# One fused GNN and mixture-of-experts layer on one core: the neighbour sum as plain fp32 matmuls instead of three split terms

## The chip, the cores and the metric

The kernel runs on one core of one Trainium2 chip. The metric is the device time of one execution in microseconds (us), from the runs' own timing. Lower is better. Before the change the median of 3 runs is 2040.68 us (2038.07 to 2040.87).

## What is computed

128 graphs of 128 nodes with 256 features each. One layer is a graph network step followed by a mixture of 8 experts, each with a residual:

```python
def gnn(x, adj, eps, W1, b1, rms_w, W2, b2):        # x is already layer-normed
    agg = eps * x + einsum('bnm,bmd->bnd', adj, x)   # the neighbour sum
    h = einsum('bnd,dh->bnh', agg, W1) + b1          # H = 1024
    h = silu(h * rsqrt(mean(h**2) + 1e-6) * rms_w)
    return einsum('bnh,hd->bnd', h, W2) + b2

x = x + gnn(layernorm(x), adj, ...)
t = layernorm(x)                                     # 16384 tokens
probs = softmax(t @ router_w.T); top 2, renormalised
x = x + t + sum over the 2 chosen experts of weight * (gelu(t @ w1[e] + b1[e]) @ w2[e] + b2[e])
```

## The kernel before

The 128 graphs go through in 32 groups of 4 (`GB = 4`, `NG = 32`), so that a group has 512 tokens, one PSUM bank wide. All five engines run hand-written instruction streams with semaphores; nothing is scheduled by a compiler, so the code's order is the order on each engine. A loop over iterations `it` carries three groups at once on each engine's `body(it)`: group g = it is in the GNN's two weight matmuls, group n = it + 1 has its adjacency transposed, its neighbour sum and its mean square made, and group q = it - 1 gets its second layer norm and its router logits. From iteration 9 on the blocks of the experts (256 tokens of one expert each, `plan.run`) follow at the end of each body; an iteration with 4 blocks or more is called a burst. After group 31 only expert blocks and their combination are left, from about 1630 us on.

Numbers are kept in fp32 quality by splitting. An operand is stored as a high part in the type fp32r and a low part, which is the rest, and the helper `three` makes three fp32r matmuls: high by high, high by low, low by high (L1209 to L1211). Weights, the neighbour sum, activations and expert inputs all go this way. Only the transposes, the router logits (L1348), the column sums (L1324), the broadcast of the RMS factor (L1357) and the setup's products (L1446, L1450) are plain fp32 matmuls, with no split.

What the change touches, for group n:

- TensorE transposes the 4 adjacency tiles into bank X0 (`adjacency`, L1292). ScalarE copies the bank to `adjT_hi` (L730), VectorE subtracts to get `adjT_lo` (L1045).
- VectorE makes the layer norm `xn` (L1070). ScalarE copies it to `xn_hi` (L743), VectorE subtracts to get `xn_lo` (L1085).
- TensorE makes the neighbour sum, transposed, in `aggregate(c)` for the two halves c of the features: 4 graphs by 3 terms = 12 matmuls into bank X[c], 24 in all. Half 0 stands between `project(4)` and `project(5)`, half 1 between `project(5)` and `project(6)`.
- ScalarE copies bank X[c] to `agg` (L713). VectorE casts `agg` to `agg_hi` (L1124) and subtracts to get `agg_lo` (L1126). Between the halves VectorE also makes the first layer norm's statistics of group n + 1 (`row_stats`, L960 to L965).
- TensorE waits for the second `agg_lo` and makes `gram_rows`, 9 matmuls of 512 columns with a Gram matrix of W1 (into X0, then X1), from which VectorE (`square_form`, L989) and TensorE (`sum_squares`, L1324) get the mean square of the hidden layer before the hidden layer itself is made. In a burst `gram_rows` follows `project(7)`, in other iterations it stands between `project(6)` and `project(7)`.

On VectorE the casts come behind `low(7)` (L1026, the low part of the last activation tile), and in late iterations behind two `combine` steps (L834, L837), which wait for rows that GpSimd gathers from HBM by indirect DMA.

Of the kernel before, what the change touches and what calls it, by code (L numbers as in the profile page):

```python
# [5 lines left out]
F32 = mybir.dt.float32  # L6
# [167 lines left out]
def gnn_moe_kernel(nc, x, adj, eps, W1, b1, rms_w, W2, b2, router_w, w1, eb1, w2, eb2, out):  # L174
# [24 lines left out]
    with ExitStack() as ctx:  # L199
# [36 lines left out]
        xn_hi, xn_lo = sb("xn_hi", [P, GB, D], F32R), sb("xn_lo", [P, GB, D], F32R)  # L236
        adjT_hi, adjT_lo = sb("adjT_hi", [P, GB, N], F32R), sb("adjT_lo", [P, GB, N], F32R)
# [88 lines left out]
        for name in ["rb", "adj_hi", "silu", "act_hi", "xn_hi", "xT_sb", "agg_sb", "gelu", "gelu_hi", "bT_hi", "tanh",  # L326
                     "W_hi", "W1T_a"]:
            sem(name)
        for name in ["ones", "cols", "gram", "W_lo", "W1T_v", "epsI", "diag", "x2", "st1", "ag1", "ve1", "st2n", "ag2", "ve2", "updown", "res",
                     "xn", "xn2", "y", "act_lo", "adj_lo", "xn_lo", "agg_hi", "agg_lo", "P", "ms1", "ms2",  # L330
                     "lg", "ra", "rc", "gelu_lo", "bT_lo", "yb", "part", "part2", "sum"]:
            sem(name)
# [332 lines left out]
        def _(act):  # L665
# [31 lines left out]
            def body(it):  # L697
# [13 lines left out]
                def copy_agg(c):  # L711
                    act.wait_ge(S["agg"], K(n, c))
                    act.activation(agg[:, c, :], X[c][:, :], ACT.Copy).then_inc(S["agg_sb"], 1)  # L713
# [12 lines left out]
                if nxt:  # L726
# [3 lines left out]
                    act.activation(adjT_hi[:, :, :].rearrange("p b n -> p (b n)"), X[0][:, :], ACT.Copy).then_inc(S["adj_hi"], 1)  # L730
# [8 lines left out]
                if nxt:  # L739
                    act.wait_ge(S["xn"], GB * (n + 1))  # L740
                    if n >= 1:
                        act.wait_ge(S["agg"], K(n - 1, KC - 1))
                    act.activation(xn_hi[:, :, :], xn[:, :, :], ACT.Copy).then_inc(S["xn_hi"], 1)  # L743
# [58 lines left out]
        def _(dve):  # L802
# [183 lines left out]
            def square_form(n):  # L986
                for c in range(KC):
                    dve.wait_ge(S["V"], K(n, c))
                    dve.scalar_tensor_tensor(out=quad[:, c, :], in0=X[c][:, :], scalar=c2_col[:, c:c + 1], in1=agg[:, c, :],  # L989
# [17 lines left out]
            def body(it):  # L1007
# [35 lines left out]
                if nxt:  # L1043
                    dve.wait_ge(S["adj_hi"], n + 1)
                    dve.tensor_tensor(adjT_lo[:, :, :].rearrange("p b n -> p (b n)"), X[0][:, :],  # L1045
                                      adjT_hi[:, :, :].rearrange("p b n -> p (b n)").bitcast(F32), ALU.subtract).then_inc(S["adj_lo"], 1)
# [36 lines left out]
                if nxt:  # L1083
                    dve.wait_ge(S["xn_hi"], n + 1)
                    dve.tensor_tensor(xn_lo[:, :, :], xn[:, :, :], xn_hi[:, :, :].bitcast(F32), ALU.subtract).then_inc(S["xn_lo"], 1)  # L1085
# [32 lines left out]
                if nxt:  # L1118
                    for c in range(KC):
                        dve.wait_ge(S["agg_sb"], K(n, c))  # L1120
                        if n >= 1 and c == 0:
                            dve.wait_ge(S["hid"], J(n - 1, NJ - 1))
                            dve.wait_ge(S["V"], 2 * n)
                        dve.tensor_copy(agg_hi[:, c, :], agg[:, c, :]).then_inc(S["agg_hi"], 1)  # L1124
                        dve.wait_ge(S["agg_hi"], K(n, c))
                        dve.tensor_tensor(agg_lo[:, c, :], agg[:, c, :], agg_hi[:, c, :].bitcast(F32), ALU.subtract).then_inc(S["agg_lo"], 1)  # L1126
# [80 lines left out]
        def _(pe):  # L1207
# [42 lines left out]
            def body(it):  # L1250
# [44 lines left out]
                def aggregate(c):  # L1295
                    if c == 0:
                        pe.wait_ge(S["xn_lo"], n + 1)
                        pe.wait_ge(S["adj_lo"], n + 1)
# [8 lines left out]
                    for b in range(GB):  # L1307
                        mm = three(X[c][:, b * N:(b + 1) * N], xn_hi[:, b, cs], xn_lo[:, b, cs], adjT_hi[:, b, :], adjT_lo[:, b, :], True, True)
                    mm.then_inc(S["agg"], 1)

                def gram_rows(c):
                    if c == 0:
                        pe.wait_ge(S["agg_lo"], K(n, KC - 1))
# [183 lines left out]
```

## Time and profile before

| | |
|---|---|
| median of 3 runs | 2040.68 us (2038.07 to 2040.87) |
| the profiled execution, its time | 2041.02 us |
| its span, first to last instruction | 2039.3 us |
| mean granted TensorE clock | 0.941 of full speed |
| TensorE matmul busy | 1746.8 us (86%) |
| TensorE weight load busy | 1585.7 us (78%) |
| VectorE busy | 1385.0 us (68%) |
| ScalarE busy | 900.2 us (44%) |
| GpSimd busy | 752.2 us (37%) |

How to read the rows below: times are microseconds from the start of the span, "mean ns" is the mean duration of one instruction, and a bracket behind an instruction gives how long its engine was idle before it and what ended that. PE is TensorE's matmul, PEld its weight load (a plain fp32 matmul leaves two records of each, a split term one), DVE is VectorE, ACT ScalarE, POOL GpSimd. Matmul records overlap, so that the pace of a stream is the distance from start to start and not the duration of one record. Tile names are those of the code, with buffer numbers left out: X is a PSUM bank, and `xn<-X,c_col,agg` is `square_form`.

### The profile page before, as it was taken

How to read it: one execution, taken by the hardware profiler on the slowest of the kernel's cores; microseconds unless marked ns; L12 is line 12 of the kernel's file. 1: busy time of each engine (PE TensorE's matmuls, PEld its weight loads, DVE VectorE, ACT ScalarE, POOL GpSimd, SP SyncE). 2: the span in 40 equal slices, each digit the busy share in tenths (PEclk: the TensorE clock that was granted, in tenths of full speed). 3: DMA queues.
4: the chain of work that ended last, by engine and by line, in shares of the span. 5: the costliest groups of instructions: out<-in, count | busy, mean ns of one | idle time of the engine just before them, and what ended most of it. 6: DMA issues, size and time to landing. Idle time of an engine off the chain costs nothing. (4 is left out here: it accounts for less than half of the span.)

```text
span 2039.3 us, 34882 instructions
## 1 busy us (share of the span) xinstructions
PE 1746.8 (86%) x12007; PEld 1585.7 (78%) x12007; DVE 1385.0 (68%) x3047; ACT 900.2 (44%) x1489; POOL 752.2 (37%) x689
## 2 busy tenths in 40 slices
PE   5989898879999999999889999899999996478860
PEld 4767777768998888888878888888888886467760
DVE  3777677766777767777777777787777776265453
ACT  1444343335554545554444555444455553244430
POOL 1221121661111652333476222266422237472246
PEclk7998999999999999999999999999999998698995
DMA  5343523344333556444566544555644467698886
GB/s 194 108 172 135 174 90 103 131 146 151 112 135 126 180 174 196 161 130 152 192 231 211 161 136 139 174 173 205 224 148 151 135 215 268 212 295 263 274 289 193
DMA packets 233488, 359.77 MB, mean 176 GB/s; under 512 B 20528, under 2 KB 185312, under 8 KB 233184
## 3 DMA queue, kind: packets, MB, share of 16 engines
q1 hardware_dynamic: 208496, 290.37, 43.1%
q0 software_dynamic: 24576, 67.14, 9.9%
q8 instruction: 96, 1.57, 0.3%
q14 instruction: 80, 0.66, 0.1%
q10 hardware_dynamic: 240, 0.03, 0.0%
HBM read 344.88 MB, written 154.14 MB: 245 GB/s over the span
## 5 line engine op out<-in xcount | busy, mean ns | idle before, releaser
L614 POOL DMA_INDIRECT late<-ys,slot x256 | 261.1, 1020 | 193.5 <-issue 88.1
L1209 PE MATMUL O<-W_hi,act_hi 128*128 128x256 f32 x1024 | 305.8, 299 | 13.8 <-DVE act_lo L1026 13.4
L600 POOL DMA_INDIRECT xs<-late,slot x256 | 259.1, 1012 | 126.5 <-issue 74.1
L1210 PE MATMUL O<-W_lo,act_hi 128*128 128x256 f32 x1024 | 292.5, 286 | 0.0
L1211 PE MATMUL O<-W_hi,act_lo 128*128 128x256 f32 x1024 | 292.1, 285 | 0.0
L774 ACT ACTIVATE gelu<-F,b_of 128x256 f32<-128x256 f32 x340 | 142.9, 471 | 333.5 <-PE F L1211 302.1
L1026 DVE TENSOR_TENSOR act_lo<-y,act_hi 128x512 fp32r<-128x512 f32 x256 | 189.2, 739 | 132.3 <-ACT act_hi L709 130.2
L1144 DVE TENSOR_TENSOR gelu_lo<-gelu,gelu_hi 128x512 fp32r<-128x512 f32 x170 | 117.4, 691 | 202.9 <-ACT gelu_hi L779 202.7
L1209 PE MATMUL F<-bT_hi,w_in 128*128 128x256 f32 x680 | 216.8, 319 | 42.9 <-DMA w_in<-w1d 42.2
L703 ACT ACTIVATE y<-y,cols 128x512 f32<-128x512 f32 x256 | 184.0, 719 | 149.5 <-DVE y L1021 148.7
L1209 PE MATMUL A<-agg_hi,W_hi 128*128 128x512 f32 x512 | 218.0, 426 | 27.5 <-DVE y L1021 26.0
L1209 PEld LDWEIGHTS O<-W_hi,act_hi 128*128 128x128 f32 x1024 | 199.4, 195 | 23.9 <-DVE act_lo L1026 20.6
L639 POOL TENSOR_TENSOR rrms<-ms,neg_half 128x4 f32<-128x4 f32 x32 | 36.6, 1142 | 476.5 <-DVE ms L998 476.5
L1211 PE MATMUL A<-agg_hi,W_lo 128*128 128x512 f32 x512 | 206.2, 403 | 0.0
L1210 PE MATMUL A<-agg_lo,W_hi 128*128 128x512 f32 x512 | 206.0, 402 | 0.0
L1210 PEld LDWEIGHTS O<-W_lo,act_hi 128*128 128x128 f32 x1024 | 200.7, 196 | 3.3
L1021 DVE SCALAR_TENSOR_TENSOR y<-A,cols,rb 128x512 f32<-128x512 f32 x256 | 189.4, 743 | 18.7 <-PE A L1211 9.5
L1211 PEld LDWEIGHTS O<-W_hi,act_lo 128*128 128x128 f32 x1024 | 200.0, 195 | 0.0
L1211 PE MATMUL F<-bT_hi,w_in 128*128 128x256 f32 x680 | 197.0, 290 | 0.0
L1210 PE MATMUL F<-bT_lo,w_in 128*128 128x256 f32 x680 | 196.7, 289 | 0.0
L1209 PE MATMUL A<-w_in,gelu_hi 128*128 128x256 f32 x588 | 171.9, 292 | 23.5 <-issue 15.1
L1209 PEld LDWEIGHTS F<-bT_hi,w_in 128*128 128x128 f32 x680 | 134.6, 198 | 53.2 <-DMA w_in<-w1d 46.3
(173 smaller groups left out, 4346.8 us busy)
## 6 DMA issues: line engine op xcount, KB each, us to landing
w_in<-w1d SPq DMA_DIRECT2D x170, 512.0 KB
w_in<-w2d SPq DMA_DIRECT2D x170, 512.0 KB
xb<-xs SPq DMA_DIRECT2D x170, 256.0 KB, 3.6
ys<-late SPq DMA_DIRECT2D x170, 256.0 KB, 3.6
b_in<-b2d SPq DMA_DIRECT2D x170, 128.0 KB
x_in<-in_x_dram SPq DMA_DIRECT2D x32, 512.0 KB, 5.6
xn2d<-xn SPq DMA_DIRECT2D x32, 512.0 KB, 3.1
x2d<-x SPq DMA_DIRECT2D x32, 512.0 KB, 3.4
```

The lines of the kernel that those rows point to most:

```text
L600: pool.indirect_dma_start(xs_dram[c % 2], bass.IndirectOffsetOnAxis(ap=slot[:, c % 3, t, k:k + 1], axis=0), xst[:, g % 3, b, :], None).the ...
L614: pool.indirect_dma_start(yg[:, u % 4, k, :], None, ys_dram[c % 2], bass.IndirectOffsetOnAxis(ap=slot[:, c % 3, (g - g0) * GB + b, k:k + 1 ...
L639: pool.tensor_tensor(rrms[:, :], ms[:, 1, :], neg_half[:, :], ALU.pow).then_inc(S["powr"], 1)
L703: act.activation(y[:, J(g, j) % NA, :], y[:, J(g, j) % NA, :], ACT.Silu, scale=rms_w_col[:, j:j + 1]).then_inc(S["silu"], 1)
L774: act.activation(gelu[:, f, :], F[1][:, f * BS:(f + 1) * BS], ACT.Gelu, bias=b1_of[:, f, plan.row_of(m):plan.row_of(m) + 1]).then_inc(S["g ...
L1021: dve.scalar_tensor_tensor(out=y[:, J(g, j) % NA, :], in0=A[j % 2][:, :], scalar=b1_col[:, j:j + 1], in1=rb[:, :], op0=ALU.add, op1=ALU.mu ...
L1026: dve.tensor_tensor(act_lo[:, J(g, j) % NA, :], y[:, J(g, j) % NA, :], act_hi[:, J(g, j) % NA, :].bitcast(F32), ALU.subtract).then_inc(S[" ...
L1144: dve.tensor_tensor(gelu_lo[:, m % 2, :, :], gelu[:, :, :], gelu_hi[:, m % 2, :, :].bitcast(F32), ALU.subtract).then_inc(S["gelu_lo"], 1)
L1209: pe.matmul(dst, hi, m_hi, start=start, stop=False, skip_group_check=True)
L1210: pe.matmul(dst, hi, m_lo, start=False, stop=False, skip_group_check=True)
L1211: return pe.matmul(dst, lo, m_hi, start=False, stop=stop, skip_group_check=True)
```

## The change

The neighbour sum is made of plain fp32 matmuls. The splits of `xn` and of the transposed adjacency are gone, on ScalarE and on VectorE. The sum's high part is written by ScalarE from the bank and no longer by VectorE from `agg`; the low part is subtracted from the bank; the fp32 copy `agg`, which only `square_form` still reads, is made by ScalarE after the low part. `gram_rows` and `square_form` wait for that copy too.

```diff
@@ ScalarE
                 def copy_agg(c):
                     act.wait_ge(S["agg"], K(n, c))
+                    act.activation(agg_hi[:, c, :], X[c][:, :], ACT.Copy).then_inc(S["agg_hi"], 1)
+
+                    act.wait_ge(S["agg_lo"], K(n, c))
                     act.activation(agg[:, c, :], X[c][:, :], ACT.Copy).then_inc(S["agg_sb"], 1)
...
-                    act.activation(adjT_hi[:, :, :].rearrange("p b n -> p (b n)"), X[0][:, :], ACT.Copy).then_inc(S["adj_hi"], 1)
+                    act.activation(adjT[:, :, :].rearrange("p b n -> p (b n)"), X[0][:, :], ACT.Copy).then_inc(S["adj_sb"], 1)
...
-                if nxt:
-                    act.wait_ge(S["xn"], GB * (n + 1))
-                    if n >= 1:
-                        act.wait_ge(S["agg"], K(n - 1, KC - 1))
-                    act.activation(xn_hi[:, :, :], xn[:, :, :], ACT.Copy).then_inc(S["xn_hi"], 1)
@@ VectorE
                     dve.wait_ge(S["V"], K(n, c))
+                    dve.wait_ge(S["agg_sb"], K(n, c))
...
-                if nxt:
-                    dve.wait_ge(S["adj_hi"], n + 1)
-                    dve.tensor_tensor(adjT_lo[:, :, :].rearrange("p b n -> p (b n)"), X[0][:, :],
-                                      adjT_hi[:, :, :].rearrange("p b n -> p (b n)").bitcast(F32), ALU.subtract).then_inc(S["adj_lo"], 1)
...
-                if nxt:
-                    dve.wait_ge(S["xn_hi"], n + 1)
-                    dve.tensor_tensor(xn_lo[:, :, :], xn[:, :, :], xn_hi[:, :, :].bitcast(F32), ALU.subtract).then_inc(S["xn_lo"], 1)
...
-                        dve.wait_ge(S["agg_sb"], K(n, c))
-                        if n >= 1 and c == 0:
-                            dve.wait_ge(S["hid"], J(n - 1, NJ - 1))
-                            dve.wait_ge(S["V"], 2 * n)
-                        dve.tensor_copy(agg_hi[:, c, :], agg[:, c, :]).then_inc(S["agg_hi"], 1)
                         dve.wait_ge(S["agg_hi"], K(n, c))
-                        dve.tensor_tensor(agg_lo[:, c, :], agg[:, c, :], agg_hi[:, c, :].bitcast(F32), ALU.subtract).then_inc(S["agg_lo"], 1)
+                        dve.tensor_tensor(agg_lo[:, c, :], X[c][:, :], agg_hi[:, c, :].bitcast(F32), ALU.subtract).then_inc(S["agg_lo"], 1)
@@ TensorE
                     if c == 0:
-                        pe.wait_ge(S["xn_lo"], n + 1)
-                        pe.wait_ge(S["adj_lo"], n + 1)
+                        pe.wait_ge(S["xn"], GB * (n + 1))
+                        pe.wait_ge(S["adj_sb"], n + 1)
...
                     for b in range(GB):
-                        mm = three(X[c][:, b * N:(b + 1) * N], xn_hi[:, b, cs], xn_lo[:, b, cs], adjT_hi[:, b, :], adjT_lo[:, b, :], True, True)
+                        mm = pe.matmul(X[c][:, b * N:(b + 1) * N], xn[:, b, cs], adjT[:, b, :], start=True, stop=True, skip_group_check=True)
                     mm.then_inc(S["agg"], 1)
...
                         pe.wait_ge(S["agg_lo"], K(n, KC - 1))
+                        pe.wait_ge(S["agg_sb"], K(n, 0))
...
                     else:
+                        pe.wait_ge(S["agg_sb"], K(n, 1))
...
-                            pe.wait_ge(S["adj_lo"], n + 1)
+                            pe.wait_ge(S["adj_sb"], n + 1)
```

VectorE's queue around the neighbour sum of group 3 (iteration 2), first before the change and then with it, where the same steps have other line numbers:

```order
L1026 TENSOR_TENSOR act_lo<-y,act_hi 128x512 x2
L1124 CAST agg_hi<-agg 128x512
L1126 TENSOR_TENSOR agg_lo<-agg,agg_hi 128x512
L960 BN_STATS stats<-x_in 128x6 x4
L963 BN_AGGR mean_var<-stats 128x2 x4
L965 TENSOR_SCALAR var_eps<-mean_var 128x4
L1124 CAST agg_hi<-agg 128x512
L1126 TENSOR_TENSOR agg_lo<-agg,agg_hi 128x512
L989 SCALAR_TENSOR_TENSOR xn<-X,c_col,agg 128x512 x2
```

```order
L1024 TENSOR_TENSOR act_lo<-y,act_hi 128x512 x2
L1112 TENSOR_TENSOR agg_lo<-X,agg_hi 128x512
L957 BN_STATS stats<-x_in 128x6 x4
L960 BN_AGGR mean_var<-stats 128x2 x4
L962 TENSOR_SCALAR var_eps<-mean_var 128x4
L1112 TENSOR_TENSOR agg_lo<-X,agg_hi 128x512
L987 SCALAR_TENSOR_TENSOR xn<-X,c_col,agg 128x512 x2
```

The two casts have left VectorE's queue; the subtractions keep their places on both sides of the statistics, and read the bank.

ScalarE's queue at the same place, before and with the change:

```order
L709 ACTIVATE act_hi<-y 128x512
L713 ACTIVATE agg<-X 128x512 x2
L689 ACTIVATE w_in<-late 128x512 x4
L695 ACTIVATE rb<-X 128x512
L703 ACTIVATE y<-y,cols 128x512
```

```order
L708 ACTIVATE act_hi<-y 128x512
L712 ACTIVATE agg_hi<-X 128x512
L715 ACTIVATE agg<-X 128x512
L712 ACTIVATE agg_hi<-X 128x512
L715 ACTIVATE agg<-X 128x512
L688 ACTIVATE w_in<-late 128x512 x4
```

ScalarE now reads each bank twice, and the second half's high part stands behind the first half's copy, which waits for VectorE.

## Rows read from the trace of the kernel before

**Rows 1.** The page: TensorE's and VectorE's busy time over the span.
```profile
PE 1746.8 (86%) x12007; PEld 1585.7 (78%) x12007; DVE 1385.0 (68%) x3047; ACT 900.2 (44%) x1489; POOL 752.2 (37%) x689
```

**Rows 2.** Busy time by stretch: us, each engine's busy time (instructions), TensorE's clock, DMA.
```profile
60.00:400.00 340.00, 298.92 (x1862) 256.15 (x1861) 249.92 (x573) 135.30 (x215) 78.77 (x59) 0.96 0.39 132
400.00:1630.00 1230.00, 1150.42 (x8075) 1049.09 (x8073) 898.24 (x1971) 611.78 (x997) 464.25 (x412) 0.98 0.50 165
```

**Rows 3.** TensorE's waits, 60 to 400 us, then 400 to 1630: total, times, longest.
```profile
PE X L1209 <- DVE agg_lo L1126: 10.4, 8, 3.8
...
PE X L1209 <- DVE agg_lo L1126: 26.8, 17, 3.0
```

**Rows 4.** TensorE, timeline: half 0 of group 19's sum, and the matmul behind it.
```profile
940.11 0.22 PE L1209 MATMUL X<-adjT_hi,xn_hi 128*128 128x128 f32 x1
...
941.39 0.33 PE L1209 MATMUL O<-W_hi,act_hi 128*128 128x256 f32 x1
```

**Rows 5.** TensorE, timelines: the setup's plain fp32 products, full clock and half.
```profile
20.30 3.07 PE L1446 MATMUL X<-late 128*128 128x128 f32 x26
...
16.74 2.98 PE L1446 MATMUL X<-late 128*128 128x128 f32 x13
```

**Rows 6.** VectorE, timeline of group 13 (a routing iteration), and TensorE's next matmul.
```profile
604.21 1.22 DVE L1085 TENSOR_TENSOR xn_lo<-xn,xn_hi 128x1024 fp32r<-128x1024 f32 x1
...
614.33 0.41 DVE L1124 CAST agg_hi<-agg 128x512 fp32r<-128x512 f32 x1
614.78 0.69 DVE L1126 TENSOR_TENSOR agg_lo<-agg,agg_hi 128x512 fp32r<-128x512 f32 x1
615.39 1.40 DVE L960 BATCH_NORM_STATS2 stats<-x_in 128x6 f32<-128x256 f32 x4
...
617.31 0.42 DVE L1124 CAST agg_hi<-agg 128x512 fp32r<-128x512 f32 x1
617.77 0.69 DVE L1126 TENSOR_TENSOR agg_lo<-agg,agg_hi 128x512 fp32r<-128x512 f32 x1
...
618.52 0.50 PE L1209 MATMUL X<-agg_hi,G_hi 128*128 128x512 f32 x1 [2.37 <-DVE agg_lo L1126]
```

**Rows 7.** Group 4, timelines of VectorE and TensorE.
```profile
200.13 0.43 DVE L1124 CAST agg_hi<-agg 128x512 fp32r<-128x512 f32 x1 [0.51 <-ACT agg L713]
...
204.34 0.50 PE L1209 MATMUL X<-agg_hi,G_hi 128*128 128x512 f32 x1 [0.69 <-DVE agg_lo L1126]
```

**Rows 8.** Group 11, timelines of VectorE and TensorE.
```profile
513.01 0.69 DVE L1126 TENSOR_TENSOR agg_lo<-agg,agg_hi 128x512 fp32r<-128x512 f32 x1
...
514.27 0.39 PE L1209 MATMUL X<-agg_hi,G_hi 128*128 128x512 f32 x1
```

**Rows 9.** Group 28, timeline of VectorE.
```profile
1455.44 0.48 DVE L834 SCALAR_TENSOR_TENSOR late<-late,weight 128x256 f32<-128x256 f32 x1 [1.06 <-DMA late<-ys,slot]
...
1456.36 0.69 DVE L1026 TENSOR_TENSOR act_lo<-y,act_hi 128x512 fp32r<-128x512 f32 x1
```

**Rows 10.** Group 0, timelines of VectorE and TensorE.
```profile
34.16 2.38 DVE L1085 TENSOR_TENSOR xn_lo<-xn,xn_hi 128x1024 fp32r<-128x1024 f32 x1 [1.12 <-ACT xn_hi L743]
...
36.60 0.47 PE L1209 MATMUL X<-adjT_hi,xn_hi 128*128 128x128 f32 x1 [6.21 <-DVE xn_lo L1085]
```

**Rows 11.** All groups by line: the subtraction for the adjacency, ScalarE's copy of the bank.
```profile
L1045 DVE TENSOR_TENSOR adjT_lo<-X,adjT_hi 128x512 fp32r<-128x512 f32 x32 | 21.9, 685 | 1.8 <-ACT adjT_hi L730 1.8
...
L713 ACT ACTIVATE agg<-X 128x512 f32<-128x512 f32 x64 | 38.2, 597 | 73.5 <-PE X L1211 73.5
```

**Rows 12.** Group 10, timeline of TensorE: a block's rows arrive late.
```profile
453.15 0.85 PE L1219 MATMUL F<-ident,xb 128*128 128x128 f32 x4 [3.91 <-DMA xb<-xs]
```

**Rows 13.** ScalarE, timeline behind group 19's copies: the next work.
```profile
953.86 0.84 ACT L774 ACTIVATE gelu<-F,b_of 128x256 f32<-128x256 f32 x2 [7.62 <-PE F L1211]
```

**Rows 14.** Busy time by stretch: the Gram matmuls of group 21 and of group 13.
```profile
1064.41:1068.17 3.76, 3.75 (x9) 2.98 (x10) 0.75 (x1) 0.00 (x0) 2.84 (x3) 0.55 0.30 105
618.52:620.85 2.33, 2.33 (x11) 1.95 (x12) 0.64 (x1) 0.00 (x0) 0.00 (x0) 1.00 0.03 7
```

More of the change, by code:

```diff
@@ L235, in gnn_moe_kernel @@
         quad = xn[:, :, :].rearrange("p b d -> p (b d)").rearrange("p (k t) -> p k t", k=KC)
-        xn_hi, xn_lo = sb("xn_hi", [P, GB, D], F32R), sb("xn_lo", [P, GB, D], F32R)
-        adjT_hi, adjT_lo = sb("adjT_hi", [P, GB, N], F32R), sb("adjT_lo", [P, GB, N], F32R)
+        adjT = sb("adjT", [P, GB, N])
         agg = sb("agg", [P, KC, T])
@@ L325, in gnn_moe_kernel @@
             sem(name)
-        for name in ["rb", "adj_hi", "silu", "act_hi", "xn_hi", "xT_sb", "agg_sb", "gelu", "gelu_hi", "bT_hi", "tanh",
+        for name in ["rb", "adj_sb", "silu", "act_hi", "xT_sb", "agg_hi", "agg_sb", "gelu", "gelu_hi", "bT_hi", "tanh",
                      "W_hi", "W1T_a"]:
@@ L329, in gnn_moe_kernel @@
         for name in ["ones", "cols", "gram", "W_lo", "W1T_v", "epsI", "diag", "x2", "st1", "ag1", "ve1", "st2n", "ag2", "ve2", "updown", "res",
-                     "xn", "xn2", "y", "act_lo", "adj_lo", "xn_lo", "agg_hi", "agg_lo", "P", "ms1", "ms2",
+                     "xn", "xn2", "y", "act_lo", "agg_lo", "P", "ms1", "ms2",
                      "lg", "ra", "rc", "gelu_lo", "bT_lo", "yb", "part", "part2", "sum"]:
```

## The prediction

> **What bounds the kernel now.** I read the page first, then the busy time by stretch, then TensorE's waits, and last the timelines of single groups. The page puts TensorE ahead of every other engine, 86% busy against VectorE's 68% [rows 1]. By stretch, the part in which groups are processed is TensorE's: 1150 of 1230 us are busy between 400 and 1630 us, at a clock of 0.98 [rows 2]. So time that leaves TensorE's queue there leaves the kernel, if TensorE doesn't just wait longer for somebody else. The waits name the one place where the change meets such a wait: the first Gram matmul waits for VectorE's second `agg_lo`, 8 times for 10.4 us before 400 us and 17 times for 26.8 us after it [rows 3]; the other 7 of the 32 are group 0 (before 60 us) and six that do not wait at all. Therefore each group has to be counted as the smaller of two gains: what TensorE's queue gets shorter by, plus the wait that stood there, and what the chain through ScalarE and VectorE to the second `agg_lo` gets shorter by.
>
> **TensorE's part.** Half a neighbour sum takes 941.39 - 940.11 = 1.28 us for 12 matmuls, 107 ns each [rows 4], so a group takes 2.56 us. The new matmul, plain fp32, 128 by 128 by 128, is in the trace: the setup makes 24 of exactly this shape. Each leaves two records, and 26 records take (3.07 - 0.275) / 25 = 0.112 us each from start to start at full clock (0.275 us is the length of the last one), and (2.98 - 0.42) / 12 = 0.213 us at the half clock [rows 5]. Eight matmuls are 16 records, 16 x 0.112 = 1.79 us. TensorE saves 2.56 - 1.79 = 0.77 us a group, half of it in each half of the sum.
>
> This row must be weighed against a rule. The Trainium skill (FP8 and Floating Point Precision, section TensorE Precision Notes) says that true fp32 takes four passes through the array; three split terms are three passes, so by the count of passes the change is a loss. The setup's row prices the whole matmul, passes and all, at 0.22 us against 0.32 us for three split terms here, so the sum goes by the row.
>
> **The chain to the second `agg_lo`.** VectorE's casts cost 614.78 - 614.33 = 0.45 us and 617.77 - 617.31 = 0.46 us of its queue, one on either side of 1.92 us of statistics [rows 6]. ScalarE's copy, 0.6 us [rows 11], stood ahead of the first cast; now the high part stands there at the same price. The chain loses both casts, 0.9 us. New in it is the second high part: it waits on ScalarE for the first `agg_lo` and the first copy, 0.6 + 0.6 us = 1.2 us, beside VectorE's 1.92 us of statistics, so it costs nothing while those are there. The last group has none: two casts (0.9 us) go and 1.2 us come, plus a semaphore's hop, 0.4 us worse. The subtraction out of the bank I price as the one of the adjacency, which reads a bank: 0.685 us [rows 11] against 0.69 [rows 6], nothing.
>
> The removed `xn_lo` (1.2 us) stands earlier in VectorE's queue. What it brings reaches the Gram matmuls only where VectorE does not wait between the two places. That is so in the groups whose iteration also routes a chunk and has no late gather, 7, 13 and 25: between `xn_lo` and the cast of group 13 VectorE is busy without a pause [rows 6]. Elsewhere VectorE waits for TensorE's last hidden tile, ScalarE's `act_hi` or, late, for gathered rows right ahead of its `low(7)` [rows 9], and the 1.2 us become a longer wait. `adjT_lo` (0.69 us) is swallowed the same way everywhere but in group 0.
>
> **The sum, by kind of group.**
> - Group 0: the prologue has nothing beside it. `adjT_lo` 0.6, the wait for `xn_hi` 1.12 and `xn_lo` 2.38 us go [rows 10, 11], 4.1 us; its first half runs at half clock, 4 fewer records by 0.213 = 0.85 us; casts 0.9. Together 5.9 us. TensorE waits 6.21 us there [rows 10], so it can follow.
> - Groups 1 to 6: TensorE waits 0.7 us, and the cast itself waits for ScalarE's copy, which waits for half 0 [rows 7]. The chain starts 0.39 us earlier and loses 0.9: 1.3 us; TensorE's own bound is 0.77 + 0.69 = 1.46. 6 x 1.3 = 7.8.
> - Groups 11, 12, 15, 17 and 30: no wait; `agg_lo` is done when or before TensorE comes, at 513.70 for 514.27 in group 11 [rows 8]. 5 x 0.77 = 3.9.
> - Groups 7, 13, 25: waits of 2.4 us and more; chain 0.9 + 1.2 = 2.1. 3 x 2.06 = 6.2.
> - Groups 8, 14, 16, 18 to 24 and 26 to 29, 14 of them: the chain behind `low(7)` decides, 14 x 0.9 = 12.6.
> - Group 31: 0.4 lost. Group 9, whose queue is slowed by a shared stretch: 0.4. Group 10: TensorE stands 3.91 us for a block's rows from HBM [rows 12] between the sum and the Gram matmuls; 0.
>
> 5.9 + 7.8 + 3.9 + 6.2 + 12.6 - 0.4 + 0.4 + 0 = 36.4 us.
>
> **What I cost at nothing.** ScalarE's `agg` copy of half 1 now ends some 0.7 us after the second `agg_lo`; the third Gram product, which waits for it, starts 1.4 us after the first (two thirds of 2.33 us would be 1.5) [rows 14]. ScalarE's next work comes after 7.62 us of idleness [rows 13], of which the later copy takes about 6. Where a block's transposes are read first (some 11 iterations), its high part now stands behind the copy, and VectorE's `square_form` comes up to 1 us later; the first expert block or `project(7)` lies over that. With that cover gone it would be 11 us in all. ScalarE gains a copy of 0.6 us a half and loses `xn_hi`. What follows the Gram matmuls is TensorE's queue again, so an earlier start moves everything behind it, and the tail after 1630 us is only moved.
>
> The profiled execution took 2041.02 us, 0.3 above the median. 2041.0 - 36.4 = 2004.6; against the median I say **2004 us**.
>
> **The rivals.**
> 1. Only TensorE's shortening arrives, because the chain of copies gets no shorter (the new hop to ScalarE and back costs what the casts did): 32 x 0.77 = 24.6 us, 2016 us. For it: two engines now alternate on a bank four times. Against: 1.92 us of statistics cover the hop. 15%.
> 2. `xn_lo` counts everywhere VectorE is behind. Each of the 14 groups gets the smaller of its wait + 0.77 and 2.06, on average 1.8 us, 25.6 in all instead of 12.6, and two groups' half-clock Gram matmuls, which follow a wait of 2.4 us, run at full clock, 3 us. With 1 us more in the early groups: 53 us, 1987 us. Against: the pauses ahead of `low(7)` [rows 9]. 12%.
> 3. The rule of passes, as a mechanism here: each plain matmul is four passes at a split term's pace, 4 x 0.107 = 0.43 us, 3.44 us a group, 0.88 more than now. Groups whose Gram matmul waits for VectorE hide part or all and keep up to 0.9 of the chain; the others lose up to 0.88. Summed over the same kinds that leaves about 9 us of gain, 2031 us. This is what the Trainium skill's four passes (the page above) would mean; the setup's two records of 0.112 us speak against it. 4%.
> 4. Slower: TensorE's granted clock falls to 1.2 GHz over the sum and the Gram matmuls. The sum's 16 records then take 16 x (0.213 - 0.112) = 1.6 us more [rows 5], and the Gram matmuls 3.76 us instead of 2.33 at 2.4 GHz [rows 14], 1.4 more: 3.0 us a group. It cancels the gain from 36.4 / 3.0 = 12 groups on; in half of the groups it costs 48 us, 2052 us. For it: the level does fall now and then, the mean of 0.96 and 0.98 [rows 2] being 8% of 340 and 4% of 1230 us, 76 us, at half clock, and group 21's Gram matmuls are among them. Against: in the setup the clock rose while only these plain matmuls ran [rows 5]. 4%.
>
> **How the numbers follow.** The forecast's own case has 62%, with 1996 to 2012 as its range: 14 groups by up to 0.4 us more, group 0 by up to 3 us less if its next loads haven't landed, and the Gram matmuls of four or so groups more or fewer at half clock, 1.4 us each. 3% are left for no change at all, other than these. The range of 1990 to 2019 takes in rival 1 and part of rival 2. Faster by over 0.2% (4 us, about what a measurement of this kernel can tell from none): forecast, rivals 1, 2 and 3, 0.92. Within 0.2%: 0.03. Slower: 0.05, rival 4 and mishaps of its kind.
>
> **What would show it.** The sum's matmuls: 16 records a group, 0.112 us apart, about 0.9 us a half. VectorE's time from the first `agg_lo` to the end of the second: 1.92 + 0.6 + 0.69 = 3.2 us, against 3.7 with a cast between. TensorE's wait for `agg_lo`: in groups 1 to 6 down to about 0.2 us, in groups like 11 still none, in groups like 28 about the same as before (TensorE comes 0.77 and VectorE 0.9 us earlier). Group 0's sum starts near 32.5 us instead of 36.6. Wrong it would be if records stand 0.2 us apart at full clock, if VectorE waits for ScalarE's second high part, or if the clock between 400 and 1630 us falls below 0.96.

## The result, and the profile after

The changed kernel takes 1975.82 us (1971.91 to 1977.92, 4 runs) where the kernel before, on the same chip, takes 2040.16 (2038.07 to 2040.87, 4 runs): a ratio of 0.9684, 95% interval 0.9667 to 0.9701. It is faster by 64 us. The forecast was 36, and the range ended at 1990, so the prediction was wrong: right in direction, far too small in size.

The profiled execution took 1971.91 us, its span is 1970.2. The page's busy times, for [rows 1]:

```profile
PE 1695.7 (86%) x11751; PEld 1546.5 (78%) x11751; DVE 1343.4 (68%) x2919; ACT 908.8 (46%) x1521; POOL 751.6 (38%) x689
```

TensorE is busy 51 us less, of which the sum's own records are 27 us (95.9 to 69.1); VectorE has 42 us less. The shares of both stand where they were, since the span shrank with them. The same two stretches as in [rows 2], with the same columns:

```profile
60.00:400.00 340.00, 303.32 (x1926) 261.74 (x1925) 249.08 (x580) 143.33 (x233) 104.00 (x84) 0.97 0.44 148
400.00:1630.00 1230.00, 1151.11 (x8153) 1056.62 (x8153) 901.66 (x1945) 641.35 (x1060) 465.99 (x415) 0.98 0.52 171
```

TensorE is as busy as before and its clock no lower. Its waits, from 60 to 400 us and then from 400 to 1566 (total us, times, longest), answer to [rows 3]:

```profile
PE A L1195 <- DVE y L1019: 12.9, 13, 1.1
...
PE X L1195 <- DVE agg_lo L1112: 7.9, 9, 3.3
...
PE O L1195 <- DVE act_lo L1024: 22.9, 20, 2.6
PE X L1195 <- DVE agg_lo L1112: 22.2, 18, 1.5
```

The wait for `agg_lo` is 30.1 us where it was 37.2, hardly less than before. Now the timelines of group 19, first TensorE with both halves of the sum and the matmul behind each, for [rows 4]:

```profile
886.64 1.05 PE L1294 MATMUL X<-adjT,xn 128*128 128x128 f32 x8
887.45 0.36 PE L1195 MATMUL O<-W_hi,act_hi 128*128 128x256 f32 x1
...
888.94 1.06 PE L1294 MATMUL X<-adjT,xn 128*128 128x128 f32 x8
889.97 0.39 PE L1195 MATMUL O<-W_hi,act_hi 128*128 128x256 f32 x1
```

Then VectorE, from the last activation tile's low part on:

```profile
892.85 0.73 DVE L1024 TENSOR_TENSOR act_lo<-y,act_hi 128x512 fp32r<-128x512 f32 x1
893.50 0.68 DVE L1112 TENSOR_TENSOR agg_lo<-X,agg_hi 128x512 fp32r<-128x512 f32 x1
894.10 1.40 DVE L957 BATCH_NORM_STATS2 stats<-x_in 128x6 f32<-128x256 f32 x4
...
896.02 0.68 DVE L1112 TENSOR_TENSOR agg_lo<-X,agg_hi 128x512 fp32r<-128x512 f32 x1
```

Eight records stand (1.06 - 0.275) / 7 = 0.112 us apart, the price of [rows 5]. From its start to that of the next matmul half 0 takes 887.45 - 886.64 = 0.81 us, as most halves do, for 1.29 in most before: 0.48 us less a half, 0.96 a group, where 0.77 was forecast. The second low part ends 896.70 - 893.50 = 3.20 us after the first one starts, as forecast. But the first one starts at 893.50, six microseconds after half 0 was done (887.45), and directly behind `low(7)` with no pause: VectorE is late, and no matmul made earlier helps there.

Where the 69 us of span went, cut at the first transpose of each group: 9.0 us before group 1's (group 0's sum starts at 29.30 for 36.60), 55.0 in the 30 periods from group 1 to 30, 5.1 in the tail. The 30 periods, added up by what TensorE does in them:

```
hidden(6) and the logits, waits included   -24
project(3), hidden(7), project(4)          -29
the two halves of the sum                  -21 at their place
hidden(4)                                   -6
from the sum to the next transpose         +22
the rest                                    +4
```

The two first lines are 53 us at places that the prediction never priced, and the last stretch, where it looked for the gain of the chain, became longer. The logits' line in group 11: ScalarE before, and TensorE's logits.

```profile
498.36 1.06 ACT L743 ACTIVATE xn_hi<-xn 128x1024 fp32r<-128x1024 f32 x1 [2.05 <-DVE xn L1070]
499.33 0.71 ACT L703 ACTIVATE y<-y,cols 128x512 f32<-128x512 f32 x1
500.06 0.63 ACT L709 ACTIVATE act_hi<-y 128x512 fp32r<-128x512 f32 x1
500.60 0.58 ACT L719 ACTIVATE xT<-X 128x512 f32<-128x512 f32 x1
...
501.23 0.95 PE L1348 MATMUL X<-cols,xT 128*128 128x8 f32 x7 [0.54 <-ACT xT L719]
```

The same place after:

```profile
461.44 0.71 ACT L702 ACTIVATE y<-y,cols 128x512 f32<-128x512 f32 x1
462.18 0.63 ACT L708 ACTIVATE act_hi<-y 128x512 fp32r<-128x512 f32 x1
462.85 0.60 ACT L721 ACTIVATE xT<-X 128x512 f32<-128x512 f32 x1
...
465.75 0.95 PE L1336 MATMUL X<-cols,xT 128*128 128x8 f32 x8
```

The copy `xn_hi` waits 2.05 us for VectorE's layer norm, and behind it stand `silu(3)`, `high(3)` and the copy of `xT` for which TensorE waits 0.54 us, in each of 29 groups. Then TensorE ran part of its next matmuls at the lower level of its clock, 1.2 GHz, in 14 of these groups (granted clock from `project(3)` to the sum 0.57 to 0.86); behind the same logits after the change it did so in none (1.00 in all 29). The 6 matmuls of `hidden(7)` while group 4's sum is next, by stretch (columns as above; the granted clock is the third number from the end), before and then after:

```profile
193.15:195.88 2.73, 2.73 (x7) 2.15 (x8) 1.99 (x4) 2.66 (x4) 0.00 (x0) 0.50 0.10 39
```

```profile
169.87:171.35 1.48, 1.48 (x6) 1.23 (x7) 1.38 (x4) 1.45 (x3) 0.00 (x0) 1.00 0.88 354
```

### The profile page after: what moved, and what is told of

Read it like the earlier page. It is cut to its first block and busy times, and to the rows that moved or that the text cites. A ratio compares the mean times of both kernels' runs of the same rounds, so it can differ in the third digit from the quotient of the medians.

```text
span 1970.2 us, 34308 instructions
## 1 busy us (share of the span) xinstructions
PE 1695.7 (86%) x11751; PEld 1546.5 (78%) x11751; DVE 1343.4 (68%) x2919; ACT 908.8 (46%) x1521; POOL 751.6 (38%) x689
## 5 line engine op out<-in xcount | busy, mean ns | idle before, releaser
L1024 DVE TENSOR_TENSOR act_lo<-y,act_hi 128x512 fp32r<-128x512 f32 x256 | 233.8, 913 | 86.9 <-ACT act_hi L708 85.0
L1196 PE MATMUL O<-W_lo,act_hi 128*128 128x256 f32 x1024 | 287.9, 281 | 0.0
L1197 PE MATMUL O<-W_hi,act_lo 128*128 128x256 f32 x1024 | 287.8, 281 | 0.0
L1195 PE MATMUL A<-agg_hi,W_hi 128*128 128x512 f32 x512 | 212.6, 415 | 22.9 <-DVE y L1019 21.7
L1195 PEld LDWEIGHTS O<-W_hi,act_hi 128*128 128x128 f32 x1024 | 194.9, 190 | 38.8 <-DVE act_lo L1024 35.8
L1196 PEld LDWEIGHTS O<-W_lo,act_hi 128*128 128x128 f32 x1024 | 195.7, 191 | 2.9
L1197 PEld LDWEIGHTS O<-W_hi,act_lo 128*128 128x128 f32 x1024 | 194.9, 190 | 0.0
```

The lines of the kernel that those rows point to most:

```text
L1024: dve.tensor_tensor(act_lo[:, J(g, j) % NA, :], y[:, J(g, j) % NA, :], act_hi[:, J(g, j) % NA, :].bitcast(F32), ALU.subtract).then_inc(S[" ...
L1195: pe.matmul(dst, hi, m_hi, start=start, stop=False, skip_group_check=True)
L1196: pe.matmul(dst, hi, m_lo, start=False, stop=False, skip_group_check=True)
L1197: return pe.matmul(dst, lo, m_hi, start=False, stop=stop, skip_group_check=True)
```

## The experiments

Theory Q: the gain beyond the forecast is ScalarE's queue, freed of `xn_hi`. Theory V: it is VectorE's, freed of `xn_lo` and the casts. In the expectations of the chain alone, the longer sum and the two held additions V says more: VectorE's queue sets when the low parts of the sum start, whatever TensorE does. An operation that is put back writes a spare tile that nobody reads.

**One split step put back at a time, in the changed kernel.** ScalarE's copy at the place of `xn_hi`:

```diff
+                if nxt:
+                    act.wait_ge(S["xn"], GB * (n + 1))
+                    act.activation(spare_a[:, :, :], xn[:, :, :], ACT.Copy).then_inc(S["spare_a"], 1)
```

> The changed kernel (1976 us, 70 us of gain in the profile) with ScalarE's copy of xn (128x1024) put back at its old place behind high(2), into a tile that nobody reads; all else as changed. Theory Q (ScalarE's queue): the removed copy stood ahead of silu(3), high(3) and the second xT copy, so TensorE waited about 0.5 us for xT ahead of the logits in every group, and its clock fell behind many of them; putting it back costs 0.7 to 1.1 us in each of 31 groups plus some of the half-clock stretches, 25 to 35 us in all: 2001 to 2011 us. Rival V (VectorE's relief, 1.2 us of xn_lo and 0.7 of adjT_lo a group, is what paid): ScalarE has idle time there, at most 5 us: up to 1981 us.

VectorE's subtraction of 1024 elements at the place of `xn_lo`, waiting for nothing new:

```diff
+                    dve.tensor_tensor(spare_v[:, :, :], xn[:, :, :], xn[:, :, :], ALU.subtract).then_inc(S["spare_v"], 1)
```

> The changed kernel with VectorE's subtraction over xn (128x1024, 1.2 us) put back at its old place behind the residual, into a tile that nobody reads. Theory Q: VectorE waits between there and the Gram matmuls anyway except in the routing iterations and where hidden(7) waits for y(5); 0 to 8 us: 1976 to 1984 us. Rival V: 0.7 us or more in each group, 20 to 30 us: 1996 to 2006 us.

VectorE's subtraction at the place of `adjT_lo`:

```diff
+                    dve.tensor_tensor(spare_j[:, :], adjT[:, :, :].rearrange("p b n -> p (b n)"),
+                                      adjT[:, :, :].rearrange("p b n -> p (b n)"), ALU.subtract).then_inc(S["spare_j"], 1)
```

> The changed kernel with a VectorE subtraction of 128x512 put back at the place of adjT_lo, behind low(0), into a tile that nobody reads. Both theories: y(2) comes 0.6 us later and hidden(4) waits for it, 0.3 us in some 20 groups, so 4 to 9 us: 1980 to 1985 us. If it were swallowed, as I forecast: 1976 us.

All three together:

> The changed kernel with all three pieces of split work put back, without effect on the result: ScalarE's copy of xn, VectorE's subtraction over xn, VectorE's subtraction at adjT_lo's place. What is left of the change is the plain matmuls and the new way to agg_hi and agg_lo. Theory Q: the three are worth together what the forecast missed, so the time is near the forecast's 2004 us, 2000 to 2015 us. If they cost more together than apart (a wait ahead of the logits that also drops the clock), above 2010.

Measured: the copy 1992.24 (1985.26 to 1997.16; ratio to before 0.976, 0.9723 to 0.9798), VectorE's large subtraction 1985.17 (0.9725, 0.9683 to 0.9767), the small one 1975.0 (0.9664, 0.963 to 0.9699), all three 2014.65 (0.9873, 0.9837 to 0.9908). So the copy is worth 16 us, the large subtraction 9, the small one nothing, and together they are worth 39. Of the expectations, the copy lies between Q's 2001 to 2011 and V's 1981, the large subtraction just above Q's 1984 and far below V's 1996, the small one where the prediction had it and not where both theories did, and all three within Q's range. Neither Q nor V alone is right: both steps count, the copy more, and 14 of the 39 us show only when they are there together. The small subtraction does lengthen `hidden(4)` by 6 us in all at its place, and they are made good behind the Gram matmuls. With the copy back, TensorE waits for `xT` again (60 to 1600 us):

```profile
PE X L1340 <- ACT xT L722: 16.0, 30, 0.5
```

The lower clock is back with it, again in 14 groups. Over groups 2 to 30 that kernel needs 44 us more than the changed one from `hidden(6)` to the sum, and 35 us less from the sum to the next transposes; the likely reason for the second stands below, at what VectorE loses its time to.

With the large subtraction back it is `hidden(j)` that waits for VectorE's `y`, 41.4 us for 20.6 in the changed kernel; the lines are of the two kernels in this order:

```profile
PE A L1201 <- DVE y L1020: 41.4, 47, 2.1
```

```profile
PE A L1195 <- DVE y L1019: 20.6, 26, 1.7
```

**Only the copy moved, in the kernel before:** `xn_hi` behind `copy_xT(1)` instead of ahead of `silu(3)`.

```diff
-                if nxt:
-                    act.wait_ge(S["xn"], GB * (n + 1))
...
-                    act.activation(xn_hi[:, :, :], xn[:, :, :], ACT.Copy).then_inc(S["xn_hi"], 1)
                 if gnn:
                     silu(3)
                     high(3)
                 if prv:
                     copy_xT(1)
+                if nxt:
...
+                    act.activation(xn_hi[:, :, :], xn[:, :, :], ACT.Copy).then_inc(S["xn_hi"], 1)
```

> The kernel before with one move: ScalarE's copy xn_hi stands behind the second xT copy instead of behind high(2). Nothing is removed; VectorE's xn_lo, behind the residual, gets its input some 2 us later. Theory Q: TensorE no longer waits for xT ahead of the logits and its clock stays up there, 20 us or more of gain: 2010 to 2022 us. Rival V: the work is all still there, so within 5 us of 2040.

Measured 2033.93 (2026.89 to 2040.76, 10 runs), ratio 0.9966, 0.9948 to 0.9985. A miss for Q. The wait for `xT` is gone and `hidden(6)` with the logits is 24 us shorter over the 30 periods, as in the changed kernel, but 15 us of it are given back between the sum and the next transposes, and `hidden(j)` waits 38.9 us for `y`. The lower clock behind the logits is left in 2 groups, and even that brings only 6 us. Taking TensorE's waits away early in a group pays only if VectorE can follow.

**The chain of the casts undone**, in the changed kernel: ScalarE copies to `agg`, VectorE casts and subtracts, as before.

```diff
-                    act.activation(agg_hi[:, c, :], X[c][:, :], ACT.Copy).then_inc(S["agg_hi"], 1)
...
+                        dve.tensor_copy(agg_hi[:, c, :], agg[:, c, :]).then_inc(S["agg_hi"], 1)
                         dve.wait_ge(S["agg_hi"], K(n, c))
-                        dve.tensor_tensor(agg_lo[:, c, :], X[c][:, :], agg_hi[:, c, :].bitcast(F32), ALU.subtract).then_inc(S["agg_lo"], 1)
+                        dve.tensor_tensor(agg_lo[:, c, :], agg[:, c, :], agg_hi[:, c, :].bitcast(F32), ALU.subtract).then_inc(S["agg_lo"], 1)
```

> The changed kernel with the old way from the bank to the sum's parts: ScalarE copies to agg, VectorE casts agg to agg_hi and subtracts from agg. Plain matmuls stay. By the forecast's step (0.9 us in 23 groups, 20 us and more): 1996 to 2003 us. By the comparison of the two traces, where the stretch behind the sums did not get shorter in the late groups: 5 to 12 us, 1981 to 1988 us.

Measured 2006.01 (2003.78 to 2009.45; ratio 0.9825, 0.9788 to 0.9862): the chain is worth 30 us, 1 us a group, a little over its 0.9. The stretch behind the sums had led me to expect 5 to 12, which is refuted.

**The plain matmuls alone**: this old chain and the three splits back, so that the matmuls differ from the kernel before, and two small things with them: nobody waits for what the put-back steps write, and the subtraction at the place of `adjT_lo` reads SBUF and not the bank.

> Only the matmuls of the change: plain fp32 products, but the split work of xn and the adjacency runs beside them without effect, and the old way from the bank to agg_hi and agg_lo. By TensorE's bound alone, 0.77 to 0.9 us a group: 2040 - 25 to 29 = 2011 to 2015 us, if the new chain is worth about 10 us over the kernel with all splits back.

Measured 2038.91 (2031.36 to 2056.67, 10 runs), ratio 0.9996, 0.997 to 1.0023: nothing, give or take 5 us, where 25 to 29 were expected. TensorE's sums are 25 us shorter over the 30 periods, and its wait for `agg_lo` is longer (60 to 1600 us; this kernel, then the one before):

```profile
PE X L1213 <- DVE agg_lo L1130: 53.3, 26, 4.2
```

```profile
PE X L1209 <- DVE agg_lo L1126: 36.8, 24, 3.8
```

**The chain alone**, in the kernel before, with 24 split matmuls and all splits:

```diff
                     act.wait_ge(S["agg"], K(n, c))
+                    act.activation(agg_hi[:, c, :], X[c][:, :], ACT.Copy).then_inc(S["agg_hi"], 1)
+
+                    act.wait_ge(S["agg_lo"], K(n, c))
                     act.activation(agg[:, c, :], X[c][:, :], ACT.Copy).then_inc(S["agg_sb"], 1)
...
-                        dve.tensor_copy(agg_hi[:, c, :], agg[:, c, :]).then_inc(S["agg_hi"], 1)
```

> The kernel before with the new chain alone: 24 split matmuls and all three splits stay, ScalarE writes the aggregate's high part from the bank and VectorE reads the bank for the low part. The kernel that differs from it by the plain matmuls alone took 2014.7. Theory V (the first half of the sum ends before VectorE is ready for it, so TensorE's saving is lost in a wait): 2010 to 2020. Rival T (the matmuls' 0.8 us a group count once the chain is short): 2030 to 2037.

Measured 2014.4 (2013.31 to 2016.51; ratio 0.9862, 0.9839 to 0.9885). The kernel with the three splits put back differs from it by the plain matmuls (and by nobody waiting for the splits) and took 2014.65. So the chain alone is worth 28 us over before, and the matmuls again nothing.

**The sum made longer**, in the changed kernel: one more split matmul ahead of each plain one, overwritten by it.

```diff
                     for b in range(GB):
+                        if n >= 1:
+                            pe.matmul(X[c][:, b * N:(b + 1) * N], G_hi[:, 0, :], G_lo[:, 0, :], start=True, stop=True, skip_group_check=True)
                         mm = pe.matmul(X[c][:, b * N:(b + 1) * N], xn[:, b, cs], adjT[:, b, :], start=True, stop=True, skip_group_check=True)
```

> The changed kernel with one more matmul of split operands ahead of each plain one of the sum, in groups 1 to 31, overwritten by the plain one: TensorE is back at about 8 x 0.107 = 0.86 us more a group and nothing else changes. Theory V: VectorE is late for the sum anyway in most groups, 1976 to 1984. Rival T (a microsecond on TensorE is a microsecond, once the splits are gone): 1998 to 2005.

Measured 1972.15 (1962.01 to 1973.89; ratio 0.9642, 0.9607 to 0.9678): TensorE has 0.90 us more a group (a half takes 1.26 us for 0.81), and the kernel is no slower; it is even a little faster than V's 1976 to 1984. What happens between the sum and the Gram matmuls, averaged over groups 1 to 30 of each profile (the second column is the first low part's start behind the earliest start that half 0's end and ScalarE's copy allow, 1.13 us with the old chain and 0.67 with the new one):

```
                         sum's start to Gram   VectorE late for the first low part
before                          8.30                   1.62
plain matmuls only              8.25                   2.00
chain only                      7.82                   1.77
chain only, plain matmuls       7.09                   1.75
changed kernel                  7.93                   2.50
changed, sum longer             8.17                   2.31
gathers first                   7.74                   2.33
addition behind 1st low part    7.30                   1.49
addition behind 2nd low part    6.85                   1.48
```

"Chain only, plain matmuls" is the kernel with all three splits put back. Some 0.9 us of matmuls more or less moves the Gram matmuls by 0.05, 0.24 and 0.73 us in the three pairs. It arrives where VectorE is not late: in groups 1, 5 and 6 they come after 5.62 us with the new chain and split matmuls and after 4.99 with plain ones, in groups 11 and 12 after 6.8 to 6.9 and 5.9 to 6.0. In groups 1 to 6 before, the cast starts right behind half 0 [rows 7]; there half 0's 0.48 us count and half 1's hardly do, since VectorE makes the row statistics meanwhile. From group 16 on VectorE comes 0.5 to 5.0 us late in the kernel before and 2.3 to 5.5 in the changed one. So V holds for the late groups only. In the early ones the saving does reach the Gram matmuls, and is lost further on: in the pair that differs by 0.73 us a group, 21 us are won up to the Gram matmuls over groups 2 to 30, and 17 are given back, 10 of them between `project(3)` and the sum, where the clock is lower in 18 groups for 12. Why it is lost is not shown.

**What VectorE loses its time to.** In the changed kernel the low part of an activation tile takes 2.45 us in many groups. Group 11, VectorE and GpSimd:

```profile
464.13 2.45 DVE L1024 TENSOR_TENSOR act_lo<-y,act_hi 128x512 fp32r<-128x512 f32 x1
```

```profile
463.63 2.40 POOL L628 TENSOR_TENSOR x_in<-x_in,b_row 128x1024 f32<-128x1024 f32 x1 [6.56 <-DVE xn L1064]
```

The subtraction ends at 466.58, 0.55 us after GpSimd's addition (466.03), as if it had stood still until then. The Trainium skill (SBUF — State Buffer, section SBUF: two separate sides) says this: VectorE and GpSimd share a port pair, an operation with two SBUF inputs needs it, and whoever starts first holds it for its whole instruction. The traces agree: `act_lo`, which reads two SBUF tiles, took 0.67 to 0.74 us in the 213 cases without one of GpSimd's additions beside it and up to 2.46 with one, and `agg_lo`, which reads a bank, took 0.67 to 0.69 in the kernel of the addition held back, where 23 of 64 have an addition beside them. In five groups of the changed kernel the low part had started first: it kept its 0.68 to 0.69 us, and GpSimd's other addition, to the adjacency, took 1.57 to 1.61 us instead of 1.28. In five others that addition followed directly behind GpSimd's scatters, and the low part took 2.0 to 2.3 us although its record starts 0.2 to 0.4 us ahead of the addition's; no run separates what the scatters do there. Before, in group 11, the same addition ran from 498.40 to 500.80, while VectorE stood waiting for the `act_hi` that the copy `xn_hi` held up:

```profile
500.73 0.69 DVE L1026 TENSOR_TENSOR act_lo<-y,act_hi 128x512 fp32r<-128x512 f32 x1 [1.74 <-ACT act_hi L709]
```

So the removed copy gave back VectorE's pause of 1.74 us and handed it to the addition: 35 low parts of over 1.2 us after, 57 us beyond their 0.69 in all, for 11 and 12.5 us before (27 of the 35 stand beside the long addition, 8 beside the one to the adjacency). With the copy at its place there are 9 to 14 in every kernel, whatever else it has: 9 with the copy alone put back, 11 with all three split steps, 11 with the chain alone. Without it, in the order of GpSimd's queue as it was, there are 33 to 37, and 37 with 58 us also in the kernel before with only the copy moved, which is where most of that kernel's gain can have gone: VectorE has 45 us more of them than before. The copy holds VectorE up, and shields it from the addition too. By line, before, before with the copy moved, and after:

```profile
L1026 DVE TENSOR_TENSOR act_lo<-y,act_hi 128x512 fp32r<-128x512 f32 x256 | 189.2, 739 | 132.3 <-ACT act_hi L709 130.2
```

```profile
L1026 DVE TENSOR_TENSOR act_lo<-y,act_hi 128x512 fp32r<-128x512 f32 x256 | 234.6, 916 | 77.3 <-ACT act_hi L709 75.2
```

```profile
L1024 DVE TENSOR_TENSOR act_lo<-y,act_hi 128x512 fp32r<-128x512 f32 x256 | 233.8, 913 | 86.9 <-ACT act_hi L708 85.0
```

That suggests better versions. **GpSimd's gathers first**, ahead of its two additions and of the wait for `xn`:

```diff
+                for g in plan.at(plan.combine, it):
+                    gather(g)
                 if n < NG:
                     if n + 1 < NG:
                         add_eps(n + 1)
                     pool.wait_ge(S["xn"], GB * (n + 1))
...
-                for g in plan.at(plan.combine, it):
-                    gather(g)
```

> A version that may beat both: the changed kernel, with GpSimd's eight gathers issued ahead of the waits for the adjacency's DMA and for xn, instead of behind the addition to x_in. In the 14 or so late groups two combine steps ahead of low(7) wait for gathered rows, and act_lo(7) and agg_lo with them (22.9 us and 22.2 us of TensorE's waits after 400 us). If the gathers' start is the cause: 15 to 30 us less, 1946 to 1961 us. If the rows are late because the blocks' outputs are: no gain, 1974 to 1978 us. If GpSimd's queue then delays the adjacency or the residual: slower, 1985 us.

Measured 1960.62 (1951.23 to 1962.9; ratio 0.9591, 0.9549 to 0.9632), 15 us less. Two things changed at once: VectorE's waits for gathered rows, 17.8 us before, are gone, and only 26 low parts are long, 43 us beyond their price instead of 57. Which of them brought the 15 us is not separated.

**The addition held back** in that kernel, behind the scatters of the body, until the first low part of the sum:

```diff
                 for g, ts in halves[:2]:
                     scatter(g, ts)
                 if n < NG:
+                    pool.wait_ge(S["xn"], GB * (n + 1))
+                    pool.wait_ge(S["agg_lo"], K(n, 0))
...
+                    pool.tensor_tensor(x_in[:, n % 3, :, :], x_in[:, n % 3, :, :],
+                                       b2_row[:, :].unsqueeze(1).broadcast_to([P, GB, D]), ALU.add).then_inc(S["xb"], 1)
```

> The gathers issued first as in the run before, and GpSimd's 2.4-us addition to x_in held until the first low part of the aggregate is written, where VectorE goes on to the row statistics (0.41 us each with or without an addition beside them). In the gathers-first kernel (1960.6) 26 of the low parts took 2.45 us instead of 0.69 beside an addition, 43 us of VectorE in all. Theory V (VectorE's queue sets when the two low parts of the aggregate start in the later groups): the long ones go, and a third to two thirds of the 43 us come through, 1932 to 1948. Rival S (VectorE only waits longer for ScalarE or TensorE): 1957 to 1964.

Measured 1935.03 (1927.5 to 1946.06; ratio 0.9462, 0.9433 to 0.9492), 26 us less, within V's range: 5 low parts are long. The scatters now stand ahead of the addition too, and in the bursts are issued some 2 us earlier; this run doesn't separate that, but the next one moves the addition alone. By line, the low parts, and the small addition to the variances that now meets GpSimd's:

```profile
L1025 DVE TENSOR_TENSOR act_lo<-y,act_hi 128x512 fp32r<-128x512 f32 x256 | 180.5, 705 | 91.1 <-ACT act_hi L709 90.8
...
L963 DVE TENSOR_SCALAR var_eps<-mean_var 128x4 f32<-128x4 f32 x32 | 19.4, 606 | 1.1
```

**Held until the second low part:**

```diff
-                    pool.wait_ge(S["agg_lo"], K(n, 0))
+                    pool.wait_ge(S["agg_lo"], K(n, 1))
```

> As the run before (1935.0), with GpSimd's addition held until the second low part too. In that run's profile VectorE's small addition to the variances beside GpSimd took 0.80 us instead of 0.20 in 22 of 32 groups, between the two low parts, and the logit sums' wait for the second low part ended 0.63 us later for it. Theory V: that comes back, 22 x 0.6 = 13 us at most, 1922 to 1930, unless the addition meets another step behind the low parts. Rival: it only meets VectorE's low parts in the experts' blocks, whose successors wait: 1933 to 1942.

Measured 1922.49 (1917.56 to 1923.21; ratio 0.9406, 0.9378 to 0.9434), another 12.5 us, at the end of V's range, and the addition to the variances is back at its price:

```profile
L963 DVE TENSOR_SCALAR var_eps<-mean_var 128x4 f32<-128x4 f32 x32 | 6.3, 198 | 1.1
```

This version beats the kernel before by 119 us, and the changed one by about 53 through the order of GpSimd's queue alone.

## Why the prediction was wrong

The forecast by cause, from its own sum, beside what the runs give. Each of the two first parts was measured with the other one there and without it:

```
                          forecast   measured
the three splits            7.7      33 to 39  (2038.91 - 2006.01; 2014.65 - 1975.82)
the chain of casts         21.2      24 to 30  (2038.91 - 2014.65; 2006.01 - 1975.82)
the plain matmuls           7.5       0        (2038.91 against 2039.88; 2014.65 against 2014.40; 1972.15 against 1975.82)
sum                        36.4      64
```

The first range is without the new chain and with it, the second with the splits there and gone: together they bring 63 us, 6 of them only together. The forecast's parts are: splits 4.1 in group 0 and 3 x 1.2; casts 0.9 in groups 0 to 6, 7, 13, 25 and the 14 others, less group 31; matmuls the rest.

- **The step that failed** is the price of the removed splits, 7.7 us for 33 to 39, and in it first of all the line under "What I cost at nothing": "ScalarE gains a copy of 0.6 us a half and loses `xn_hi`". The loss was booked against the gain as ScalarE's busy time. It is a queue: the copy waits for `xn`, and `silu(3)`, `high(3)` and the copy of `xT` stood behind it. Put back alone it costs 16 us. The wait for `xT`, 0.5 us in 29 groups, stood in the waits of the kernel before and was not read, because only the change's own consumer was followed and not who was queued behind.
- **Group 0** was right in kind. Its sum starts at 29.30, not near 32.5, but 1.9 us of that are not the change's: its first transposes start at 27.41 us in this profile, and at 28.7 to 30.2 in those of all 13 other kernels, the kernel before among them with 29.28. From the transposes to the sum 7.3 us became 1.9, 5.4 less for the 4.1 of the forecast; with the split steps there but nobody waiting for their results it is 3.8.
- **`xn_lo`** was to be "a longer wait" outside three groups; alone it costs 9 us: it delays `scaled(5)`, and `hidden(7)` waits for that `y`, not only the low parts at the end. **`adjT_lo`** was to be swallowed, and is: 1975.0.
- **The chain** was right in mechanism: 3.2 us between the low parts where 3.2 was forecast, and from the sum's start to the Gram matmuls 1.33 us less in groups 1, 5 and 6 (6.32 to 4.99) for 1.3; the chain alone gives 0.70 of that (6.32 to 5.62), the matmuls the rest. In size it was 3 to 9 us short.
- **TensorE's part** was right as a price, 0.112 us a record, a little low as a saving (0.96 us a group for 0.77), and wrong as a gain. TensorE's 0.77 us were counted in full in five groups without a wait. In groups such as 11 and 12 the Gram matmuls do come 0.9 us earlier for it, but the kernel does not end earlier: what is won up to one place was taken to be won for the whole.
- **The rivals.** The rule of four passes (rival 3) is refuted by the sum's own records, and so is rival 4: the clock is 0.97 and 0.98 in the two stretches. Rival 2, `xn_lo` counting everywhere, came nearest with 1987, but had only 12%, and the copy was missing from it too; `xn_lo` alone is worth 9 us. The range had no case for a gain at a place that no part of the prediction spoke of.

Open: where the time that the plain matmuls save is lost; which of the three split steps, or which pair, carries the 14 us that show only with all three; how the lower clock level behind the logits shares the 29 us of `project(3)` to `project(4)` with the waits for `y`; in the kernel with only the copy moved, `hidden(7)` was 9 us shorter and `project(3)` 9 us longer. The tail's 5 us were not separated either.

## What to carry to other kernels

When an operation leaves a queue, list what stood behind it, for each engine, and look for a wait on any of those, however short: half a microsecond in 29 groups, with the lower clock behind 14 of them, was the sign of a copy worth 16 of the 64 us. Then ask what an engine that comes earlier will run beside: here VectorE lost 45 us more than before to GpSimd's additions. Before booking time that the busiest engine saves, find out whether the step that it hands over to is idle when it arrives; then put the same work back or make it longer, and if the time does not move, that engine is not the bound there. And when VectorE is the bound, see which of its two-input SBUF operations run beside GpSimd's, since moving GpSimd's work away from them cost nothing and brought 38 us here, 12.5 of them by moving the addition alone.

## What the hardware showed

- One GpSimd addition of 2.4 us holds VectorE's 0.69-us subtraction of two SBUF tiles up to 2.46 us in the changed kernel, the addition to the variances (four elements a partition) 0.74 to 0.81 for mostly 0.17, and the in-place scaling of `x2` (one SBUF tile and scalars) too: four of them took 4.38 us in group 3 of the kernel before, beside two additions, and 1.37 in group 11 after. In the kernel of the addition held back, 88 statistics (0.41 us) and 23 low parts read from a bank (0.68 us) beside an addition kept their time, as did 30 `y` of the changed kernel (0.74 us), which read a bank too. GpSimd's long addition took 2.34 to 2.44 us in the changed kernel. The four scalings and the additions beside them, before:

```profile
145.32 4.38 DVE L1079 TENSOR_SCALAR x<-x,up,down 128x256 f32<-128x256 f32 x4
```

```profile
145.79 1.38 POOL L582 TENSOR_TENSOR adj_in<-adj_in,eps_ident 128x512 f32<-128x512 f32 x1 [10.41 <-DMA adj_in<-in_adj_dram]
147.14 2.41 POOL L629 TENSOR_TENSOR x_in<-x_in,b_row 128x1024 f32<-128x1024 f32 x1
```

- TensorE's granted clock fell from 2.4 to 1.2 GHz behind a wait of 0.5 us and the 16 records of 8-column logits in 14 of 29 groups before and in 14 with the copy put back. With no wait ahead of the same records it stayed at 2.4 in all 29 of the changed kernel, and fell in 2 of the kernel before with the copy moved.
